# A two-layer cross-attention kernel: another order of the calls of all engines, and the first two passes and the last written out

## The edit

Three things are done. The calls of TensorE, ScalarE, VectorE, GpSimd and SyncE, and the table of banks, get another order; in it the Q0T chunks and the scores of units 0 and 1 come ahead of the first feed-forward block, ff4, K0T0 and vca come ahead of the scores of unit 4, and the load of M comes first in `one_pass`. The loop runs over passes 2 to 31 only. Passes 0, 1 and 32 are written out, without the blocks that have no step there; `left_out` adds to the semaphores what these blocks would have added (on TensorE by a matmul of one element, on the other engines behind a drain). SyncE's passes 0 and 1 still issue the transfers of left-out blocks; its last pass leaves out only the loads for the next step and the load of M. The arithmetic of the blocks that stay is the same. The order, SyncE's part, and TensorE's part of the diff, cut; the other engines' parts are of the same kind.

```diff
@@ -119,12 +119,12 @@
 START = jobs_of("mT mB G")
 
 BODY = jobs_of("""
-    ff0 Q0T0 Q0T1 XT0_0 Q0T2 XT0_1 ff1 K1T0 K1T1 S0 S1 K1T2 Q1T0 S2 S3 mx0 Q1T1 Q1T2 V0_0 mx1 T0 T1
-    ff2 ff3 S4 S5 T2 vca S6 S7 V1_0 T3 S8 S9 mx2 S10 K0T0 T4 S11 T5 S12 S13 T6 V1_1 mx3 T7 caT0 caT1
-    T8 mT T9 T10 T11 T12 T13 mB ff4 outT1_0 ff5 ff6 ff7 outT1_1 K0T1 outM1_0 outM1_1 ff8 s4 XT1_0
-    XT1_1 ff9 Q2T0 Q2T1 Q2T2 K0T2 S14 S15 y1 S16 S17 S18 V0_1 K2T0 mx4 S19 S20 S21 T14 S22 S23 K2T1
-    S24 T15 S25 mx5 T16 S26 T17 T18 T19 T20 p4T T21 mx6 S27 T22 T23 y0 mx7 T24 T25 K2T2 outT2_0 V2_0
-    outT2_1 T26 T27 outM2_0 hs0 outM2_1 outT0_0 hs1 V2_1 outM0_0 outT0_1 XT2_0 XT2_1 G outM0_1
+    Q0T0 Q0T1 S0 S1 ff0 Q0T2 XT0_0 XT0_1 ff1 V0_0 mx0 K1T0 K1T1 T0 S2 K1T2 Q1T0 S3 ff2 Q1T1 ff3 ff4
+    Q1T2 K0T0 mx1 T1 vca S4 S5 V1_0 T2 S6 S7 T3 S8 S9 mx2 S10 K0T1 T4 T5 S11 V1_1 T6 S12 T7 S13 caT0
+    mx3 T8 caT1 T9 T10 T11 s4 K0T2 T12 mT T13 V0_1 outT1_0 ff5 outM1_0 outT1_1 ff6 outM1_1 mB XT1_0
+    ff7 K2T0 XT1_1 ff8 Q2T0 K2T1 Q2T1 Q2T2 ff9 S14 S15 S16 S17 y1 S18 S19 mx4 S20 S21 S22 T14 S23
+    S24 T15 S25 mx5 T16 p4T T17 T18 T19 T20 S26 T21 mx6 S27 T22 T23 y0 outT2_0 mx7 K2T2 T24 T25
+    outM2_0 outT2_1 V2_0 T26 T27 hs0 outM2_1 outT0_0 hs1 V2_1 outM0_0 outT0_1 XT2_0 XT2_1 G outM0_1
 """)
 TAIL = jobs_of(" ".join(f"ff{t}" for t in range(FFT)) + " y0 y1")
 
@@ -446,7 +446,9 @@
                 sp.wait_ge(vx_ready, i * G + G)
                 load_step(i + 1)
 
-            def one_pass(i, stores):
+            def one_pass(i, stores, last=False):
+                if not last:
+                    load_products(i)
                 put_low(i, "Q0T", 0, Q0s, cQ, Q_PARTS)
                 put_low(i, "Q0T", 1, Q0s, cQ, Q_PARTS)
                 put_low(i, "Q0T", 2, Q0s, cQ, Q_PARTS)
@@ -456,20 +458,20 @@
                 put_split(i, "Q1T", 0, Qs, cQ, Q_PARTS)
                 put_split(i, "Q1T", 1, Qs, cQ, Q_PARTS)
                 put_split(i, "Q1T", 2, Qs, cQ, Q_PARTS)
-                load_products(i)
-                load_next(i)
+                if not last:
+                    load_next(i)
                 put_low(i, "K0T", 0, K0s, cK, K_PARTS)
                 put_low(i, "K0T", 1, K0s, cK, K_PARTS)
                 stack_cross_keys(i)
                 put_split(i, "Q2T", 0, Qs, cQ, Q_PARTS)
                 put_split(i, "Q2T", 1, Qs, cQ, Q_PARTS)
+                put_next(i, "K2T", 0)
                 put_split(i, "Q2T", 2, Qs, cQ, Q_PARTS)
                 put_low(i, "K0T", 2, K0s, cK, K_PARTS)
-                put_next(i, "K2T", 0)
+                put_out(i, 0, stores)
+                put_out(i, 1, stores)
                 put_next(i, "K2T", 1)
                 put_next(i, "K2T", 2)
-                put_out(i, 0, stores)
-                put_out(i, 1, stores)
 
             for dst, n in ((ident[:, :], "ident"), (ln_b[:, :, :], "ln_b"), (ln_g[:, :, :], "ln_g"),
                            (mask0[:, :], "mask0"), (mask_ca[:, :], "mask_ca"), (maskv[:, :], "maskv")):
@@ -493,8 +495,11 @@
             sp.wait_ge(M4_last, 16)
             one_pass(0, False)
             one_pass(1, False)
-            with sp.Fori(2, STEPS + 1) as i:
+            with sp.Fori(2, STEPS) as i:
                 one_pass(i, True)
+            one_pass(STEPS, True, True)
+            for landed in stacked["K0T"]:
+                sp.wait_ge(landed, (STEPS + 1) * 48)
             for b in range(G):
                 sp.wait_ge(v_done, v_job(STEPS + 1, TAIL_JOBS, f"y{b}"))
...
-            with nc.Fori(0, STEPS + 1, engines=[pe.engine], hint_back_edge=True) as i:
+            def left_out(i, j_full_by=0, pv_done_by=0):
+
+                n = min(filled[0], PER["J"] - 1)
+                for k in range(max(j_full_by, 1)):
+                    bank_free(i, LOOP_JOBS, min(n + k, PER["J"] - 1))
+                o = j_bank[n % J_BANKS][0:1, 0:1]
+                if pv_done_by:
+                    mm(o, one_row[:, 0:1], one_row[:, 0:1]).then_inc(pv_done, pv_done_by)
+                if j_full_by:
+                    mm(o, one_row[:, 0:1], one_row[:, 0:1]).then_inc(j_full, j_full_by)
+                filled[0] += j_full_by
+
+            i = 0
+            L = LOOP_JOBS
+            filled[0] = 0
+            chunk(i, "Q0T", 0, "Wq", x16, PASSES_X, AT0, CH0)
+            chunk(i, "Q0T", 1, "Wq", x16, PASSES_X, AT0, CH0)
+            scores(i, 0)
+            scores(i, 1)
+            left_out(i, j_full_by=1)
+            chunk(i, "Q0T", 2, "Wq", x16, PASSES_X, AT0, CH0)
+            left_out(i, j_full_by=3)
+            values(i, "V0", 0, "Wv")
+            turn_maxima(i, 0)
+            left_out(i, j_full_by=2)
+            exponents(i, 0)
+            scores(i, 2)
+            left_out(i, j_full_by=2)
+            scores(i, 3)
+            left_out(i, j_full_by=5)
+            chunk(i, "K0T", 0, "Wk", c16, PASSES_C, AT0, CH0)
+            turn_maxima(i, 1)
+            exponents(i, 1)
+            token_values(i)
+            left_out(i, j_full_by=3)
+            exponents(i, 2)
+            left_out(i, j_full_by=2)
+            exponents(i, 3)
+            attend(i, 0)
+            left_out(i, j_full_by=1)
+            attend(i, 1)
+            left_out(i, j_full_by=3)
+            chunk(i, "K0T", 1, "Wk", c16, PASSES_C, AT0, CH0)
+            left_out(i, j_full_by=2)
+            attend(i, 2)
+            left_out(i, j_full_by=2)
+            attend(i, 3)
+            left_out(i, j_full_by=4, pv_done_by=2)
+            turn_ca(i, 0)
+            left_out(i, j_full_by=2)
+            turn_ca(i, 1)
+            left_out(i, pv_done_by=2, j_full_by=3)
+            scores4(i)
+            left_out(i, pv_done_by=1)
+            chunk(i, "K0T", 2, "Wk", c16, PASSES_C, AT0, CH0)
+            left_out(i, pv_done_by=1, j_full_by=1)
+            extremes_turned(i, L)
+            left_out(i, j_full_by=1, pv_done_by=1)
+            values(i, "V0", 1, "Wv")
+            left_out(i, j_full_by=6, pv_done_by=3)
+            extremes_everywhere(i, L, 2)
+            left_out(i, j_full_by=2)
+            chunk(i, "K2T", 0, "k2", c16, PASSES_C, AT1, CH1)
+            left_out(i, j_full_by=3)
+            chunk(i, "K2T", 1, "k2", c16, PASSES_C, AT1, CH1)
+            left_out(i, j_full_by=16)
+            scores(i, 24)
...
+            with nc.Fori(2, STEPS, engines=[pe.engine], hint_back_edge=True) as i:
                 L = LOOP_JOBS
                 filled[0] = 0
-                ff(i, L, 0)
                 chunk(i, "Q0T", 0, "Wq", x16, PASSES_X, AT0, CH0)
                 chunk(i, "Q0T", 1, "Wq", x16, PASSES_X, AT0, CH0)
+                scores(i, 0)
+                scores(i, 1)
+                ff(i, L, 0)
+                chunk(i, "Q0T", 2, "Wq", x16, PASSES_X, AT0, CH0)
                 turn_norm(i, 0, 0)
-                chunk(i, "Q0T", 2, "Wq", x16, PASSES_X, AT0, CH0)
                 turn_norm(i, 0, 1)
                 ff(i, L, 1)
+                values(i, "V0", 0, "Wv")
+                turn_maxima(i, 0)
                 chunk16(i, "K1T", 0, "k1")
                 chunk16(i, "K1T", 1, "k1")
-                scores(i, 0)
-                scores(i, 1)
+                exponents(i, 0)
+                scores(i, 2)
                 chunk16(i, "K1T", 2, "k1")
                 chunk16(i, "Q1T", 0, "q1")
-                scores(i, 2)
                 scores(i, 3)
-                turn_maxima(i, 0)
+                ff(i, L, 2)
                 chunk16(i, "Q1T", 1, "q1")
+                ff(i, L, 3)
+                ff(i, L, 4)
                 chunk16(i, "Q1T", 2, "q1")
-                values(i, "V0", 0, "Wv")
+                chunk(i, "K0T", 0, "Wk", c16, PASSES_C, AT0, CH0)
                 turn_maxima(i, 1)
-                exponents(i, 0)
                 exponents(i, 1)
-                ff(i, L, 2)
-                ff(i, L, 3)
+                token_values(i)
                 scores(i, 4)
                 scores(i, 5)
+                values1(i, 0)
                 exponents(i, 2)
-                token_values(i)
                 scores(i, 6)
                 scores(i, 7)
-                values1(i, 0)
                 exponents(i, 3)
                 attend(i, 0)
                 scores(i, 8)
@@ -1836,87 +2839,85 @@
                 scores(i, 9)
...
-                attend(i, 5)
-                exponents(i, 8)
-                extremes_turned(i, L)
                 attend(i, 6)
                 exponents(i, 9)
                 exponents(i, 10)
+                attend(i, 7)
                 exponents(i, 11)
+                scores4(i)
+                attend(i, 8)
+                chunk(i, "K0T", 2, "Wk", c16, PASSES_C, AT0, CH0)
+                attend(i, 9)
                 exponents(i, 12)
-                attend(i, 7)
+                extremes_turned(i, L)
                 exponents(i, 13)
-                extremes_everywhere(i, L, 2)
-                attend(i, 8)
-                ff(i, L, 4)
-                attend(i, 9)
+                attend(i, 10)
```

(255 more changed lines are left out.)

1030 lines of the change are left out of this document (917 added, 113 removed).

## What the kernel has to compute

```python
def _mha(q, k, v, heads):                       # softmax(q k^T / sqrt(d)) v, per head
    scores = jnp.einsum('bhqd,bhkd->bhqk', qh, kh) * d ** (-0.5)
    return jnp.einsum('bhqk,bhkd->bhqd', jax.nn.softmax(scores, -1), vh)

def layer0(x, ctx):                             # x (64,128,320), ctx (64,128,192)
    enc, ca = ctx[:, :124], ctx[:, 124:]        # 124 context rows, 4 tokens
    hs = _mha(x @ Wq, enc @ Wk, enc @ Wv, 8)
    ca_q1 = einsum('btc,th->bch', ca, Wq_ca)[:, indices, :]
    ca_hs1 = _mha(ca_q1, x, x, 8)
    ca_hs2 = _mha(ca_hs1 @ Wq, ca @ Wk_ca, ca @ Wv_ca, 8)
    return (hs + ca_hs2) @ Wout + b_out + x

def layer1(x, context):                         # 20 heads of 16
    h1 = _ln(x, n1_g, n1_b)
    x = _attn(h1, h1, q1, k1, v1, o1_w, o1_b, 20) + x
    h2 = _ln(x, n2_g, n2_b)
    x = _attn(h2, context, q2, k2, v2, o2_w, o2_b, 20) + x
    h3 = _ln(x, n3_g, n3_b)
    a, g = jnp.split(h3 @ ff_w1 + ff_b1, 2, axis=-1)
    return a * gelu(g) @ ff_w2 + ff_b2 + x
```

## Baseline

| what | before |
|---|---|
| time, median of 3 runs | 3697.75 us (3693.33 to 3700.6) |
| profiled execution | 3700.3 us, span 3698.4 us, mean granted clock 0.956 |
| TensorE matmuls busy | 3427.4 us (93%) |
| ScalarE, VectorE, GpSimd busy | 2494.6, 2269.9, 2070.6 us (67%, 61%, 56%) |
| chain that ended last | TensorE 44%, issue 20%, GpSimd 11%, VectorE 7%, SyncE's queue 6%, DMA 5%, ScalarE 5% |
| first and last load of M, one a pass, 33 in all | 134.3 and 3582.5 us |

### One profiled run, no edit

The page is one execution under the profiler, slowest core; times in us unless marked ns, Lnnn a source line. Parts: engine busy times, 40 slices in busy tenths (PEclk is TensorE's granted clock), DMA queues, the critical chain, the costliest instruction groups (busy, mean ns, idle before and its releaser), DMA issues.

```text
span 3698.4 us, 114778 instructions
## 1 busy us (share of the span) xinstructions
PE 3427.4 (93%) x38842; PEld 2788.6 (75%) x38842; DVE 2269.9 (61%) x5540; ACT 2494.6 (67%) x4428; POOL 2070.6 (56%) x2307
## 2 busy tenths in 40 slices
PE   7899999999999999999999999999999999999999
PEld 7677787777777777777777777787777777777777
DVE  6566666566566656666655666665566666556665
ACT  3576676767767676776767677676767767676774
POOL 1565555556655555655555566555556655555664
PEclk6899999999999999999999999999999999999999
DMA  5211111221111122111112211111221111112111
GB/s 185 56 42 44 40 43 48 50 53 46 47 44 42 45 50 52 46 47 42 43 46 50 52 46 47 42 43 46 50 52 46 47 42 43 45 50 52 46 47 26
DMA packets 316267, 183.06 MB, mean 49 GB/s; under 512 B 50107, under 2 KB 315379, under 8 KB 315507
## 3 DMA queue, kind: packets, MB, share of 16 engines
q1 hardware_dynamic: 303936, 173.93, 18.5%
q10 hardware_dynamic: 11955, 3.04, 0.4%
HBM read 70.59 MB, written 24.67 MB: 26 GB/s over the span
## 4 chain that ended last, share of the span: by engine, by line
PE 44%; issue 20%; POOL 11%; DVE 7%; SPq 6%; ACT 5%; DMA 5%; POOLq 1%; ACTq 1%; DVEq 0%
PE bank L1487 41%; SPq L406 5%; DMA Qs<-cQ 5%; DVE mx L1104 4%; PE bank L1514 2%; ACT PT L811 2%; POOL rstd L598 2%; POOL cK L547 1%; POOL cQ L547 1%; ACT L794 1%; POOL c L592 1%; ACT P L810 1%; POOL X L517 1%; POOL rstd L597 1%; PE bank L1609 1%
## 5 line engine op out<-in xcount | busy, mean ns | idle before, releaser
L540 POOL TENSOR_TENSOR PT<-P,PT 128x512 f16<-128x512 f32 (+1 forms) x924 | 1066.9, 1156 | 808.5 <-ACT PT L811 806.2
L1487 PE MATMUL bank<-hT,w_ff_w 128*128 128x256 f16 x5440 | 644.0, 273 | 29.3 <-DVE G L1018 29.3
L1104 DVE TENSOR_REDUCE mx<-bank 128x4 f32<-128x512 f32 (+1 forms) x924 | 588.5, 682 | 115.7 <-PE bank L1487 108.3
L1487 PEld LDWEIGHTS bank<-hT,w_ff_w 128*128 128x128 f16 x5440 | 518.3, 98 | 100.5 <-DVE G L1018 41.0
L1487 PE MATMUL bank<-mxs,pick 84*128 84x128 f16 (+1 forms) x3696 | 513.6, 223 | 0.0
L1183 DVE SCALAR_TENSOR_TENSOR F<-bank,ff_b,gate 128x256 f32<-128x256 f32 x340 | 160.0, 481 | 435.9 <-ACT gate L794 435.9
L1487 PE MATMUL bank<-w_ff,F 128*128 128x320 f32 x1360 | 418.4, 443 | 1.3 <-DVE F L1183 1.3
L1487 PEld LDWEIGHTS bank<-mxs,pick 84*128 84x128 f16 (+1 forms) x3696 | 380.6, 105 | 4.0
L1487 PE MATMUL bank<-Ks,Qs 96*128 96x128 f16 x2640 | 236.0, 235 | 148.3 <-DMA Qs<-cQ 144.3
L1487 PEld LDWEIGHTS bank<-V,PT 128*128 128x128 f16 (+1 forms) x9504 | 336.2, 96 | 48.7 <-issue 23.5
L1487 PE MATMUL bank<-Qs,Ks 96*128 96x128 f16 x2640 | 359.3, 219 | 11.2 <-DVE mxs L1113 7.3
(11 more groups left out here) (290 smaller groups left out, 7310.6 us busy)
## 6 DMA issues: line engine op xcount, KB each, us to landing
Qs<-cQ SPq DMA_DIRECT2D x402, 64.0 KB, 2.6
Ks<-scratch_k SPq DMA_DIRECT2D x99, 160.0 KB, 4.6
Ks<-cK SPq DMA_DIRECT2D x198, 64.0 KB, 2.6
Q0s<-cQ SPq DMA_DIRECT2D x198, 60.0 KB
K0s<-cK SPq DMA_DIRECT2D x198, 60.0 KB
xin<-in_x SPq DMA_DIRECT2D x34, 320.0 KB, 3.5
out<-X SPq DMA_DIRECT2D x64, 160.0 KB, 1.8
xT<-in_xT SPq DMA_DIRECT2D x68, 128.0 KB, 2.1
```

The lines of the kernel that those rows point to most:

```text
L540: nc.gpsimd.tensor_tensor(PT[0:keys, n % PT_SLOTS, 1, :], P[0:keys, n % P_SLOTS, :], PT[0:keys, n % PT_SLOTS, 0, :], ALU.subtract).then_in ...
L1104: nc.vector.tensor_reduce(mx[:, g % 2, 4 * u:4 * u + 4], bank[:, :].rearrange("p (h s) -> p h s", h=4)[:, :, 0:keys], axis=AX.X, op=ALU.ma ...
L1487: return nc.tensor.matmul(o, lhsT, rhs, start=start, stop=stop)
```

## Expected

The prediction took the kernel to be bound by TensorE, its leftover mainly one wait for Qs. It summed 3697.75 - 190 (looped passes) - 97 (written-out passes) = about 3410 us, range 3330 to 3510.

## Measured

Faster: a run takes 5.4% less time than it did.

The changed kernel took 3501.3 us (median of 4, 3492.8 to 3504.7) beside 3699.2 us before (median of 4): a ratio of 0.946, interval 0.944 to 0.948. That lies inside the predicted range, near its slow end; 198 us were gained where 288 us were forecast. The profiled execution after has a span of 3490.9 us.

The account below looks back on a forecast made before the run.

Parts of the forecast that it names:

- The looped passes: The 30 looped passes: the wait for Qs and its slow clock nearly go, net 6.3 us each, 190 us.
- the three written-out passes: Passes 0, 1 and the last lose work: 50, 25 and 22 us saved, together about 97 us.
- The term for what comes back: In each looped pass, one or two microseconds return as new short waits, since fillers elsewhere become shorter.
- two moves: Before self-attention's first scores: transfers about 1.8 us earlier, and ff4, K0T0, vca (about 3.7 us) ahead; together exceeding the 4.3 us wait.
- the prediction's other move: Each pass starts with the Q0T chunks, so the transfers start about 1.8 us earlier.
- a pass bound by the queue of transfers or by latency: Pass 0 drops feed-forward, self- and cross-attention but keeps its transfers, so queue or latency bounds it: 50 us saved.

## Afterwards

### Why the time came out in the range, and which terms were wrong

- **Main cause.** The new order of the calls leaves TensorE fewer and shorter waits in the looped passes, and its clock stays full. A pass went from 107.8 to 101.8 us: 3.1 us less idle (7.2 to 4.1) and 2.9 us less busy for the same matmuls (100.6 to 97.7), as the time at 1.2 GHz fell from 7.2 to 0.2 us a pass. Over 30 passes that is 178 of the 207.5 us between the two profiled executions. With the new order alone, all 33 passes looped, the kernel took 3523.4 us: the order makes 173 of the 198 us measured.
- **The total.** The forecast was 3410 us, between 3330 and 3510; 3501.3 us lies 9 us inside the slow bound. The looped passes gave 178 of the 190 us expected, the three written-out passes 28 of the 97. The second miss, 69 us, used up most of the 100 us between the forecast and the bound.
- **The looped passes: right in size.** The prediction said that a 4.3 us wait for the transfers of Qs and the low clock behind it (0.61 over 7.7 us, about 3 us) go, less one or two that come back: 6.3 us a pass, 190 us in all. Measured: 5.9 us and 178 us. That wait fell from 144.3 to 12.9 us over the kernel, while SyncE issues the transfers at the same pace. The term for what comes back holds too: the wait lost 131.4 us, but TensorE's idle time in the looped passes only 91.8 us, so about 40 us, 1.3 us a pass, stand in other waits.
- **The looped passes: the reason, shown in part.** The prediction put the gain down to two moves: transfers issued 1.8 us earlier, and three blocks (ff4, K0T0, vca) put ahead of the waiting scores. The three blocks are needed: with the new order but these three put back, the wait came back with 3.06 us (96.8 us over the kernel) and the kernel took 3678.8 us, 155 us more than with the new order alone. They are not enough: moved alone in the old order they gave 38 us (3658.6 us). The wait shrank to 1.11 us, yet the clock still fell behind it (0.67), and a new wait for GpSimd's result opened where ff4 had stood, with a second fall of the clock (0.70). Filling that gap with three blocks more made the kernel slower, 3766.3 us: a pass of it shows three waits of 0.5 to 0.8 us that weren't there before, and others grew, as the one for the maxima of cross-attention from 0.42 to 1.07 us. Earlier transfers, the prediction's other move, could shorten the 1.11 us; the 0.75 us behind it and the 0.9 us where ff4 had stood are waits for VectorE and GpSimd. The two moves together weren't tried, so it stays open whether they carry the gain or which further moves of the order are needed, SyncE's and GpSimd's among them.
- **The clock.** The Trainium skill, page "TensorE: Matmul & The Clock Gate", section "HAM oscillation — how this bites in real kernels", tells of a kernel whose TensorE waits for a transfer in each tile and restarts at half clock each time. The trace agrees: 4.27 us of waiting, then 0.61. Its section "A second HAM failure mode: psum-queue depth-cycling" tells of a kernel that cycles through PSUM banks, where short idle times between groups of matmuls make the clock go up and down. The run with the three blocks moved alone agrees on short waits, though they are for a transfer and for VectorE: 1.11 and 0.75 us, then a granted clock of 0.67.
- **The written-out passes: the step that failed.** The prediction took the work left out as time saved: 50 us in pass 0, 25 in pass 1, 22 in pass 32, 97 in all. Measured: 31.3 us in pass 0, 1.3 us lost in pass 1 and 2.0 us lost in pass 32 with the tail. Against the new order with these passes in full, pass 1 is even 6.2 us and pass 32 with the tail 9.0 us longer. What the prediction left out is that TensorE's clock falls where its work is thinned: the granted clock is 0.58 in pass 0, 0.81 in pass 1 and 0.87 in pass 32 with the tail, beside 0.90, 1.00 and 1.00 with all blocks in.
- **Why less work took longer.** In pass 1 the feed-forward products fill TensorE's waits, and nobody reads their results. Without them it stands idle for 20.1 us instead of 4.1, and the clock falls: cut, TensorE is busy in pass 1 for 87.6 us at a mean granted clock of 0.81 and the pass takes 107.7 us; written out in full, the pass has 97.4 us of work at 1.00 and takes 101.5 us. With only the first products put back on TensorE, their results unread, it takes 103.5 us at 0.90. So it is neither the written-out code nor the drains in place of left-out blocks that make it long. For pass 32 this wasn't taken apart: put back into the loop with all its blocks, it took 138.6 us with the tail instead of 147.2.
- **Why pass 0 gave 31 us and not 50.** There the prediction expected a pass bound by the queue of transfers or by latency, and mis-sized what that costs. SyncE still issues the transfers of blocks that don't exist in this pass. Its timeline in the changed kernel's pass 0 (start, us):

```profile
120.28 7.07 SPq L406 DMA_DIRECT2D Ks<-cK  x9
127.39 5.72 SPq L406 DMA_DIRECT2D Qs<-cQ  x9
133.30 0.54 SPq L384 DMA_DIRECT2D xT<-in_xT  x1
```

  The eighteen transfers of K1T and Q1T carry nothing that is used and take 12.8 us of the queue. The chain of waits runs through them, and on through the loads of the next step and the restacking of the cross keys:

```profile
132.51 0.60 SPq L406
133.30 0.54 SPq L384
...
139.03 3.29 DMA xin<-in_x
...
150.91 6.24 DMA Ks<-scratch_k
```

  The restacking of the cross keys and the nine transfers of Q2T behind it serve nothing in pass 0 either, which has no cross-attention. The queue is not all of the pass: TensorE is busy for 49.6 of the 90.0 us, at a granted clock of 0.58. A pass 0 without these transfers wasn't tried, so how much they cost stays open.

### What to carry to other kernels

Where one engine bounds a pipeline, price an order by that engine's whole ledger of idle time and time at the low clock, not by the longest wait: here one wait filled with blocks from elsewhere opened another there, and the clock fell behind either. Before work is left out of a rare pass, ask whether it filled waits of the engine whose clock falls when it stands idle, here TensorE; 31 us of products (an estimate from their time over the whole kernel) left out of pass 1 gave nothing, and with them back it was shorter. When code is added ahead of a loop, compare the loop's own passes before and after, since its length can change with its instructions untouched.

### What was not expected of the hardware

- With 160 matmuls and their weight loads more written out in pass 1, ahead of the loop, the unchanged loop took 73 us more over 30 passes. TensorE waited 2.4 to 3.0 us at the start of 21 of them, 55.6 us in all, on nothing that the profile shows; in the changed kernel that wait is absent at this place, and so it is with pass 1 written out in full, which has more matmuls still ahead of the loop. That this is the fetching of the loop's first instructions is a guess from where it sits. The Trainium skill, page "Advanced Engine Details and Errata", section "ISA Cache", gives an instruction cache of 128 KB on TensorE, in lines of 256 instructions; no run here shows its working, as none varied the position of the loop by itself.
- A granted clock of 1.00 needed more than the absence of long waits: stretches whose longest wait was 1.1 us were followed by 0.67.
- With the new order alone, looped, most looped passes take 101.5 to 103 us and some over 104. One of 104.57 us had a granted clock of 0.97 and the next, of 101.54 us, 1.00, with the same matmuls; 2.7 of the 3.0 us between them are busy time.

```profile
1438.48:1543.05 104.57, 100.34 (x1163) 82.37 (x1162) 67.76 (x163) 75.50 (x132) 62.06 (x70) 0.97 0.20 48
1543.05:1644.59 101.54, 97.61 (x1164) 80.33 (x1163) 67.61 (x163) 75.20 (x132) 62.09 (x70) 1.00 0.20 49
```
